# Pair attention of a four-layer graph network: products contracted over all 128 rows, quotient queued ahead of the logits, adjacency multiplied into the inverse root

**Trace summary.** The page is one execution under the profiler, slowest core; times in us unless marked ns, Lnnn a source line. Parts: engine busy times, 40 slices in busy tenths (PEclk is TensorE's granted clock), DMA queues, the critical chain, the costliest instruction groups (busy, mean ns, idle before and its releaser), DMA issues. The chain is left out here.

```text
span 1773.0 us, 26321 instructions
## 1 busy us (share of the span) xinstructions
PE 1004.4 (57%) x9907; PEld 729.8 (41%) x9907; DVE 1237.1 (70%) x1930; ACT 410.0 (23%) x736; POOL 395.6 (22%) x412
## 2 busy tenths in 40 slices
PE   1321343687546635234833999300657878788598
PEld 1220111343223313223613888300445555488598
DVE  3777344699599985996275344487769999967543
ACT  1223100233212213110232655212400000044232
POOL 3454310000000000001223555531430000077221
PEclk9999999889777868665675565555779999989799
DMA  3110000000000000000000000000000000000001
GB/s 80 35 30 0 1 0 0 1 1 1 1 1 1 1 1 1 1 1 0 1 2 0 1 1 0 0 0 3 7 1 2 2 2 2 2 1 3 9 22 28
DMA packets 22777, 10.86 MB, mean 6 GB/s; under 512 B 11408, under 2 KB 22672, under 8 KB 22672
## 3 DMA queue, kind: packets, MB, share of 16 engines
q1 hardware_dynamic: 22672, 9.39, 2.2%
HBM read 7.28 MB, written 2.10 MB: 5 GB/s over the span
## 5 line engine op out<-in xcount | busy, mean ns | idle before, releaser
L814 DVE TENSOR_TENSOR room<-room 128x512 f32<-128x512 f32 (+4 forms) x264 | 202.0, 770 | 61.6 <-ACT room L762 31.8
L816 DVE TENSOR_TENSOR room<-room 128x512 f32<-128x512 f32 (+4 forms) x240 | 189.3, 789 | 0.0
L741 PE MATMUL q_agg<-room,identf 128*128 128x384 f32 (+2 forms) x200 | 81.9, 574 | 175.7 <-DVE room L829 175.7
L1861 PEld LDWEIGHTS x_gat<-PARTS,room 128*128 128x128 bf16 x3840 | 132.6, 99 | 19.6 <-issue 0.8
L1861 PE MATMUL x_gat<-PARTS,room 128*128 128x64 bf16 x3840 | 139.9, 194 | 0.0
L741 PEld LDWEIGHTS q_agg<-room,identf 128*128 128x128 f32 x200 | 45.3, 232 | 208.2 <-issue 194.0
L858 POOL COPY room<-room 128x256 f32 x16 | 6.5, 405 | 550.0 <-PEq L147 550.0
L721 PE MATMUL q_gat<-room,PARTS 128*64 128x192 bf16 (+1 forms) x1536 | 105.2, 258 | 0.0
L762 ACT COPY room<-q_gat 128x384 f32<-128x384 f32 (+1 forms) x128 | 60.2, 478 | 145.1 <-PE q_gat L721 102.1
L1858 PE MATMUL x_gat<-room 128*128 128x512 bf16 x160 | 62.2, 389 | 54.6 <-DVE room L1906 34.2
L1897 DVE TENSOR_TENSOR room<-room,x_gat 128x1024 f32<-128x1024 f32 x72 | 87.3, 1213 | 0.7 <-PE x_gat L1861 0.7
(11 more groups left out here) (352 smaller groups left out, 2624.9 us busy)
## 6 DMA issues: line engine op xcount, KB each, us to landing
room<-in_adj_dram SPq DMA_DIRECT2D x16, 256.0 KB, 2.8
out_dram<-X SPq DMA_DIRECT2D x16, 128.0 KB, 2.0
room<-in_L_gnn_W_post_dram SPq DMA_DIRECT2D x2, 96.0 KB, 2.3
room<-in_L_gnn_b_dram SPq DMA_DIRECT2D x3, 64.0 KB, 3.2
room<-in_L_gnn_W_dram SPq DMA_DIRECT2D x2, 64.0 KB, 2.0
w<-in_L_gnn_W_dram SPq DMA_DIRECT2D x3, 32.0 KB, 2.5
room<-in_L_gnn_att_W_dram SPq DMA_DIRECT2D x1, 64.0 KB, 2.5
room<-in_L_gnn_W_pre_dram SPq DMA_DIRECT2D x4, 16.0 KB, 2.2
```

The source lines that it names most:

```text
L741: nc.tensor.matmul(agg[:], identf[:], cells[:, home[m], :], start=(n == 0), stop=(n == used_orders - 1)).then_inc(summed, 1)
L814: step(nc.vector.tensor_tensor(at(low), at(one), at(other), ALU.min))
L816: step(nc.vector.tensor_tensor(at(high), at(one), at(other), ALU.max))
L1861: mm = nc.tensor.matmul(piece[:, g, :], marks[:, g * N:(g + 1) * N], PARTS[:, part, s * SG + g, :], start=False, stop=True, skip_group_che ...
```

**Starting point.**

| what | value |
|---|---|
| median of 3 runs | 1780.95 us (1779.98 to 1781.15) |
| profiled execution, its own time | 1774.76 us |
| its span | 1773.0 us |
| mean granted TensorE clock over the span | 0.803 |
| PE (matmul) busy | 1004.4 us, 57% |
| PEld (weight load) busy | 729.8 us, 41% |
| DVE busy | 1237.1 us, 70% |
| ACT busy | 410.0 us, 23% |
| POOL busy | 395.6 us, 22% |

**Reference program.**

```python
def mobius_add(x, y, c):
    num = (1.0 + 2.0 * c * xy + c * y2) * x + (1.0 - c * x2) * y
    den = 1.0 + 2.0 * c * xy + c * c * x2 * y2
    return num / jnp.maximum(den, MIN_NORM)

def logmap(p1, p2, c):
    sub = mobius_add(-p1, p2, c)
    sub_norm = _norm(sub)
    return 2.0 / sqrt_c / lambda_x(p1, c) * _artanh(sqrt_c * sub_norm) * sub / sub_norm

x_local = logmap(x_i, x_j, c)
x_self = logmap(x, x, c)
feats = jnp.concatenate([broadcast(x_self), x_local], axis=-1)
logits = jnp.einsum('bijk,ko->bijo', feats, att_W)[..., 0] + att_b[0]
att = jax.nn.sigmoid(logits) * adj
support_t = jnp.einsum('bij,bijd->bid', att, x_local)
return proj(expmap(clip(support_t), x, c), c)
```

**Patch.** Six tiles (both buffers of `JT`, `ET` and `GT`) are cleared once by GpSimd before the loop, and `den`, `gg` and `sl` then contract all 128 rows, the added ones zero; `d2` keeps 66. On VectorE `quotient(t - 1)` comes ahead of `logits(t - 2)`. On GpSimd the adjacency, which was multiplied into the finished weight after the artanh, is now multiplied into the inverse root (`mask`, ahead of `scale` and `artanh`), and `weigh` takes the product `a_` instead of `k_`. Several waits follow from that.

```diff
--- before.py
+++ after.py
@@ -1321,28 +1321,31 @@
 
                     def weigh(q):
                         pool.wait_ge(sig_ready, q + 1)
-                        pool.wait_ge(edges, q + 1)
                         if q >= 2:
                             pool.wait_ge(summed, q - 1)
-                        P.tensor_tensor(w_[q % 2], b_[q % 2], k_[q % 2], ALU.mult).then_inc(weighed, 1)
+                        P.tensor_tensor(w_[q % 2], b_[q % 2], a_[q % 2], ALU.mult).then_inc(weighed, 1)
+
+                    def mask(q):
+                        pool.wait_ge(rooted, q + 1)
+                        if q >= 2:
+                            pool.wait_ge(weight, q - 1)
+                        P.tensor_tensor(k_[q % 2], m_[q % 2], AT[:, q * QG:q * QG + QG, :], ALU.mult).then_inc(edges, 1)
 
                     def artanh(q):
-                        a, b, k, t = a_[q % 2], b_[q % 2], k_[q % 2], m_[q % 2]
+                        a, b = a_[q % 2], b_[q % 2]
                         pool.wait_ge(log_plus, q + 1)
                         pool.wait_ge(log_minus, q + 1)
                         P.tensor_tensor(a, a, b, ALU.subtract).then_inc(atanh, 1)
-                        pool.wait_ge(rooted, q + 1)
+                        pool.wait_ge(edges, q + 1)
                         pool.wait_ge(atanh, q + 1)
-                        P.tensor_tensor(a, a, t, ALU.mult).then_inc(weight, 1)
-                        pool.wait_ge(weight, q + 1)
-                        if q >= 2:
-                            pool.wait_ge(weighed, q - 1)
-                        P.tensor_tensor(k, a, AT[:, q * QG:q * QG + QG, :], ALU.mult).then_inc(edges, 1)
+                        P.tensor_tensor(a, a, k_[q % 2], ALU.mult).then_inc(weight, 1)
 
                     step = Steps(pool, ready)
                     step(P.memset(one, 1.0))
                     step(P.memset(e_scale, -2.0))
                     step(P.memset(last_row, 0.0))
+                    for t in JT + ET + GT:
+                        step(P.memset(t, 0.0))
                     step(P.memset(GX[:, :, C + 1:C + 3], 0.0))
                     step(P.tensor_copy(GX[:, :, C:C + 1], ncu.unsqueeze(2)))
                     step(P.tensor_copy(GX[:, :, C + 3:C + 4], hcox.unsqueeze(2)))
@@ -1360,9 +1363,11 @@
                         if 0 <= t - 3 < QUADS:
                             weigh(t - 3)
                         if 0 <= t - 1 < QUADS:
-                            artanh(t - 1)
+                            mask(t - 1)
                         if t + 2 < QUADS:
                             scale(t + 2)
+                        if 0 <= t - 1 < QUADS:
+                            artanh(t - 1)
 
                 @block.tensor
                 def _(pe):
@@ -1390,7 +1395,7 @@
                         if q >= 1:
                             pe.wait_ge(product, q)
                         for g in range(QG):
-                            mm = nc.tensor.matmul(den[:, g, :], JT[q % 2][0:ER, g, :], ET[q % 2][0:ER, g, :], start=True, stop=True)
+                            mm = nc.tensor.matmul(den[:, g, :], JT[q % 2][:, g, :], ET[q % 2][:, g, :], start=True, stop=True)
                         mm.then_inc(den_formed, 1)
 
                     def form_logits(q):
@@ -1398,11 +1403,11 @@
                         if q >= 1:
                             pe.wait_ge(logit_cut, q)
                         for g in range(QG):
-                            mm = nc.tensor.matmul(gg[:, g, :], JT[q % 2][0:JR, g, :], GT[q % 2][0:JR, g, :], start=True, stop=True)
+                            mm = nc.tensor.matmul(gg[:, g, :], JT[q % 2][:, g, :], GT[q % 2][:, g, :], start=True, stop=True)
                         mm.then_inc(g_formed, 1)
                         if q >= 1:
                             pe.wait_ge(logit_ready, q)
-                        nc.tensor.matmul(sl[:], last_row[0:GR, :], GT[q % 2][0:GR], start=True, stop=True).then_inc(self_spread, 1)
+                        nc.tensor.matmul(sl[:], last_row, GT[q % 2], start=True, stop=True).then_inc(self_spread, 1)
 
                     def sum_neighbours(q):
                         pe.wait_ge(weighed, q + 1)
@@ -1413,7 +1418,7 @@
                                                   start=True, stop=True)
                         mm.then_inc(summed, 1)
 
-                    pe.wait_ge(ready, 11)
+                    pe.wait_ge(ready, 17)
                     for t in range(QUADS + 3):
                         if t < QUADS:
                             turn(t)
@@ -1451,11 +1456,8 @@
                     def artanh_logs(q):
                         act.wait_ge(z_bound, q + 1)
                         if q >= 2:
-                            act.wait_ge(logit_cut, q - 1)
-                            act.wait_ge(edges, q - 1)
+                            act.wait_ge(weighed, q - 1)
                         A(a_[q % 2], d_[q % 2], ACT.Ln, bias=one).then_inc(log_plus, 1)
-                        if q >= 2:
-                            act.wait_ge(weighed, q - 1)
                         A(b_[q % 2], d_[q % 2], ACT.Ln, bias=one, scale=-1.0).then_inc(log_minus, 1)
 
                     def sigmoid(q):
@@ -1467,7 +1469,7 @@
                         act.wait_ge(soft_ready, q + 1)
                         A(b, b, ACT.Exp, scale=-1.0).then_inc(sig_ready, 1)
 
-                    act.wait_ge(ready, 11)
+                    act.wait_ge(ready, 17)
                     nc.scalar.preload_act_table_set("natural_log_exp_and_others")
                     for t in range(QUADS + 2):
                         if 0 <= t - 1 < QUADS:
@@ -1507,7 +1509,8 @@
                         dve.wait_ge(den_formed, q + 1)
                         dve.wait_ge(d2_kept, q + 1)
                         if q >= 2:
-                            dve.wait_ge(weight, q - 1)
+                            dve.wait_ge(edges, q - 1)
+                            dve.wait_ge(z_ready, q - 1)
                         V.scalar_tensor_tensor(out=m_[q % 2], in0=den[:], scalar=MIN_NORM, in1=d_[q % 2],
                                                op0=ALU.max, op1=ALU.mult).then_inc(product, 1)
 
@@ -1516,10 +1519,10 @@
                         V.tensor_scalar(SUMS[:, q * QG:q * QG + QG, :], so[q % 2][:, :, 0:C + 1], 0.5, None, ALU.mult).then_inc(stored, 1)
 
                     for t in range(QUADS + 3):
+                        if 0 <= t - 1 < QUADS:
+                            quotient(t - 1)
                         if 0 <= t - 2 < QUADS:
                             logits(t - 2)
-                        if 0 <= t - 1 < QUADS:
-                            quotient(t - 1)
                         if t < QUADS:
                             distances(t)
                         if 0 <= t - 3 < QUADS:
```

**After the run.** Change in run time: +2.1%.

The change made the kernel slower: 1813.88 us median (1811.85 to 1816.06, 4 runs) against 1780.47 us, a ratio of 1.0209 with a 95% interval of 1.0167 to 1.0251.

The account below looks back on a forecast made before the run. The prediction took TensorE to bound the pair loop, busy 147.06 of 150 us at a clock of 0.53. A gain of 52 us, less 3.5 for clears and 4 for slow turns, gave 44 us off: 1737 us, range 1724 to 1772.

Parts of the forecast that it names:

- the low clock is the price of the few contracted rows: Pair loop, TensorE: the granted clock of 0.53 comes from contracting only 66 to 69 rows; contracting 128 costs no columns.
- a turn would then take 6.8 us: Pair loop at 2.4 GHz: ScalarE bounds at 5.8 us, with waits 6.8 instead of 10.02; 16 turns give back 52 us.
- the clears cost 3.5 us: Ahead of the first turn: six clears of 128x512 at some 0.6 us each add 3.5 us.
- one or two slow turns: Start of the pair loop: one or two turns stay slow until the clock rises, costing 4 us.
- the reordered quotient and the moved mask take waits off ScalarE and GpSimd: Pair loop: the waits taken off matter only at the high clock and are inside the 6.8 us.
- The strongest way to the other side: Pair loop: clock not set by rows or falls through gaps; turns stay 10.0 to 10.7 us, 1784 us; slower 0.07, same 0.11.

**Why the prediction was wrong.**

The forecast was 1737 us, 44 us faster; measured were 1813.88 us against 1780.47, slower by 2.1%. The main cause of the outcome is the new VectorE order. The first logit step on VectorE reads the logit products (`gg`) and so frees the single PSUM tile that TensorE needs for the next ones. It now stands behind the two quotient steps, and these wait for two steps of ScalarE, the roots. The distance products (`d2`, `den`) are queued behind the logit products and started only behind them, and TensorE was idle before the logit products 60.1 us in the pair loop instead of 3.0. With that order alone added to the kernel before, the ratio was 1.0207 and a turn took 12.86 instead of 10.68 us. In each of the four pairs of kernels that differ in the order alone, it lengthened the loop of 15 turns, by 32 to 65 us. With the order put back alone in the changed kernel the ratio was 0.9883. With everything of the change kept and the logit products queued behind the distances, the wait was 0.6 us and the ratio 0.9768, which shows that the harm lies in the queue and not in the order as such. The order is not enough by itself in every company: with it and the full rows, but the mask left as it was, the ratio was 0.9964. The moved mask is the second cause, and it works only in company.

Point by point:

- **That the low clock is the price of the few contracted rows: right.** With the full rows alone the granted clock in the loop went from 0.50 (TensorE 99% busy) to 1.00 (71% busy), and the ratio was 0.9831. Gaps did not do it: with the new order alone TensorE was 83% busy at 0.50.
- **That a turn would then take 6.8 us: the mechanism was right, the size was not.** With the full rows alone it took 7.96 us, so the gain was 1.7% (about 30 us) and not 44 us. The estimate took ScalarE's busy time of 5.8 us and a lump of 1.0 us for waits. It left out that at the higher clock VectorE and GpSimd meet: the bound of the quotient took 1.37 us beside GpSimd's product, against 486 ns on the mean before, and ScalarE waited 1.69 us for it. The Trainium skill names this in "GPSIMD Engine Reference", "Specifications": GpSimd shares its SBUF interfaces with VectorE and contends with instructions in a two-port mode or with two SBUF inputs. The traces agree: the product of the quotient, with two SBUF inputs, took 0.92 us there instead of 0.68, and the logit steps, one of whose inputs is in PSUM, stay at 0.69 us. The bound has one input and one output, in SBUF; it is stretched too, but no run shows its mode. The two quotient steps together were stretched by 1.2 us, about what the turn is longer than forecast; as the other waits were not worked out, that the rest fits is luck.
- **That the clears cost 3.5 us: right.** Six took 2.84 us, and the first distance step came 3.0 us later. The other deduction, one or two slow turns, fits as well: with the full rows alone the clock was 0.74 in the first 20 us of the loop and 1.00 from 982 us on.
- **That the reordered quotient and the moved mask take waits off ScalarE and GpSimd, and are inside the 6.8 us: this is the step that failed.** They were put at nothing, and no price was worked out for them; the new order alone lengthened the 15 turns by 34.7 us, and beside rows and mask by 64.5. No wait was taken off ScalarE: before the roots it waited 89.9 us in all, against 65.0 before the change. The trace of the kernel before had what was needed: the first logit step started 0.21 us after the roots' first log and `gg` followed 0.15 us after it ended. Whatever pushes it behind both roots and both quotient steps pushes `gg`, with no second buffer to absorb it. In the changed kernel 4.78 us lie between the start of the product from which the roots are taken (1034.25 us) and the start of `gg` (1039.03 us), and the transposes cover only about one of them.
- **The strongest way to the other side that was named was a clock that falls again through gaps, at 1784 us: half right.** The gaps came, and the clock was 0.67 over the loop, where the full rows alone had 0.93, but the gap itself was not in that figure, only the clears.
- **The mask is harmless alone and not in company.** The mask is the adjacency product moved ahead on GpSimd. Alone its ratio was 0.9999. Taken out of the changed kernel it brought the ratio from 1.0209 to 0.9964. It runs beside the bound of the quotient and stretches it from 0.43 to 1.26 us, inside the chain that now sets the turn. The wait grew from 3.11 to 3.80 us, and `so`, `d2` and `den` fell back to 1.2 GHz (1.81, 2.02 and 1.91 us instead of 1.00, 1.11 and 1.06). Delay and clock together are 0.83 + 0.81 + 0.91 + 0.85 = 3.40 of the 3.45 us by which the turn grew. A needless multiply of 0.73 us in its place took the ratio from 0.9964 to 1.0141, so most of the harm is that of a short delay in this loop. Beside the new order with the short rows, where the clock is 0.50 in any case, the mask lengthened the turn from 12.86 to 13.69 us, by 0.83 us, which is the stretch of the bound and no more.
- **The gain of the rows was mostly lost under order and mask.** With the rows put back alone in the changed kernel the ratio was 1.0217, against 1.0209 with them. That kernel reached the pair loop some 17 us earlier in its profiled execution, through a higher clock in a stage that the change doesn't touch; its 15 turns took 198.5 us against 185.1. So the full rows still gave 13.4 us there, of 33.8 alone. The Trainium skill describes something near in "TensorE: Matmul & The Clock Gate", "A second HAM failure mode: psum-queue depth-cycling": with bf16 matmuls that cycle through PSUM banks, short idle times of TensorE between groups of matmuls make the clock swing between its two levels. The traces agree as to the swing: in the changed kernel `gg` to `den` ran at 1.2 GHz and only the transposes rose to 2.4 (0.60 us for four). The idle time here is one wait of 3.80 us a turn, for a tile and not from cycling banks.

What stays open: why a wait of 3.1 us leaves half of a turn at the high clock and one of 3.8 us almost nothing, and the rest of the mask's harm beyond its delay; why the clock ahead of the pair loop differs between executions; and whether the logit products queued behind the distances would also help the kernel before.

**What to carry to other kernels.**

Before moving a step in one engine's queue, ask which single-buffered tile it frees, and what stands behind that tile's next writer in the queue of the engine that waits; here one swap of two VectorE steps cost 2%, and one swap in TensorE's queue gave it back and more. The idle time by itself does not tell the harm: it was 25.0 us in the faster kernel with the full rows alone and 3.0 us before. A loop with TensorE 98% busy at 1.2 GHz and matmuls over half of the rows may gain from contracting all rows, zeros included, and the gain shrinks where gaps open in the turn (here from 33.8 to 13.4 us). Price each part of a change by itself: parts that cost nothing alone can cost 2% together when one of them closes a loop between engines. Where executions of one kernel differ, compare the stretch that was changed, and see in what clock the others ran: here the medians hid 13 us.

**What the runs showed of the hardware.**

- Zero rows count: contracting 128 instead of 67 to 69 rows, with the added rows zero, moved the granted clock from 0.50 to 1.00 at the same number of columns, while the busy share of TensorE fell from 99% to 71%.
- GpSimd beside VectorE slows both: the bound of 128x512 float32 took 426 ns alone and 1261 to 1370 ns beside a GpSimd product, and the product of the quotient about 700 ns alone and up to 1535 in the kernel with the order put back (median 1457). GpSimd's product with the sigmoid took 1294 ns on the mean before and 1599 with the full rows alone.
- It looks as if the one that starts second waited for the other: the bound ended 0.28 us behind the GpSimd product in the changed kernel (1038.28 against 1038.00) and with the full rows alone (1041.59 against 1041.31). The product of the quotient ended 0.54 us behind the mask that was already running in the kernel with the order put back (1042.00 against 1041.46). It started 0.04 us ahead of the mask in the changed kernel and took its 0.69 us, and there it was the mask that took 1.66 instead of 1.16 us.
- The granted clock of unchanged code differs between executions: 0.68 to 0.69 or 0.86 from 820 to 900 us. Executions with the latter reached the pair loop some 17 us earlier.
- A delay of 0.73 us in a loop through TensorE cost 2.3 us a turn (the mean of 11.46, 12.65 and 13.46 against 10.24 us), and the clock was lower with it (0.68 over the loop, against 0.82 without the delay).
